# Depthwise convolution with a channel gate: a unit pitch of 272 bytes, and the gate's two layers moved to VectorE around one matmul

## The diff under test

`hi` and `lo` get two words more per unit, so that a unit takes 68 words (272 bytes) in place of 66 (264 bytes); the writers and the windows of the convolution follow. The gate: VectorE multiplies the per-partition sums of the 64 channels by the first layer (4 x 64, a copy of it in each partition) and reduces them to four numbers in each partition; one matmul with ones adds the partitions and leaves the result in all of them; VectorE adds the bias, takes the positive part, multiplies by the second layer (4 numbers for each half) and reduces. ScalarE's sigmoid reads that from SBUF. The setup loads copies of the first layer by DMA.

```diff
@@ -41,6 +41,7 @@
     EDGE = RW * 8
     G = 2
     SL = KW + 1
+    UP = 2 * SL + 2
     SUB = 20 * CW
     TAB = 3 * SUB
     PLACE = (1, 2, 0)
...
-        hi = sb("hi", [P, U * G, SL], f32r)
-        lo = sb("lo", [P, U * G, SL], f32r)
+        hi = sb("hi", [P, U, UP], f32r)
+        lo = sb("lo", [P, U, UP], f32r)
...
-        mean = sb("mean", [C, 1])
-        hid = sb("hid", [R, 1])
-        ones = sb("ones", [P, 1])
+        ones = sb("ones", [P, P])
+        fc1r = sb("fc1r", [P, R, C])
+        fc1b = sb("fc1b", [P, R])
+        fc2r = sb("fc2r", [P, 2, R + 1])
+        prod = sb("prod", [P, R, C])
+        part = sb("part", [P, R])
+        hid = sb("hid", [P, R])
+        prod2 = sb("prod2", [P, 2, R])
+        gsum = sb("gsum", [P, 2])
         cbias = sb("cbias", [P, C])
-        fc2bd = sb("fc2bd", [P, 2])
         ob1 = sb("ob1", [P, 1])
-        fc1b = sb("fc1b", [R, 1])
-        fc1T = sb("fc1T", [C, P])
-        fc2T = sb("fc2T", [R, 2, P])
...
+        def runs(tile, a, z):
+
+            return tile[:, a:z, 0:G * SL].rearrange("p u (g k) -> p u g k", g=G)[:, :, :, 0:KW]
...
-                    nc.gpsimd.tensor_tensor(lo[:, G * a:G * z, 0:KW], xT[:, G * a:G * z],
-                                            hi[:, G * a:G * z, 0:KW].bitcast(f32), ALU.subtract
+                    nc.gpsimd.tensor_tensor(runs(lo, a, z), xT[:, G * a:G * z].rearrange("p (u g) k -> p u g k", g=G),
+                                            runs(hi, a, z).bitcast(f32), ALU.subtract
...
-                    nc.scalar.activation(hi[:, G * a:G * z, 0:KW], xT[:, G * a:G * z], ACT.Copy
-                                         ).then_inc(hi_done, 1)
+                    nc.scalar.activation(runs(hi, a, z), xT[:, G * a:G * z].rearrange("p (u g) k -> p u g k", g=G),
+                                         ACT.Copy).then_inc(hi_done, 1)
...
-                act.wait_ge(se_fc2, 2 * n)
+                act.wait_ge(se_step, 5 * n)
                 for h in range(2):
-                    nc.scalar.activation(gate[:, h:h + 1], ps_se[:, 2 + h:3 + h], ACT.Sigmoid,
-                                         bias=fc2bd[:, h:h + 1]).then_inc(gate_done, 1)
+                    nc.scalar.activation(gate[:, h:h + 1], gsum[:, h:h + 1], ACT.Sigmoid,
+                                         bias=fc2r[:, h, R:R + 1]).then_inc(gate_done, 1)
...
-                             (b1s, col(b1x1)), (fc2b, col(fc2_b)), (fc1s, fc1_w),
-                             (fc1b[:, :], col(fc1_b)), (fc2s, fc2_w),
+                             (b1s, col(b1x1)), (fc2s[:, R:R + 1], col(fc2_b)), (fc2s[:, 0:R], fc2_w),
+                             (fc1r[:, :, :].rearrange("p r c -> p (r c)"), bass.AP(fc1_w.tensor, 0, [[0, P], [1, R * C]])),
+                             (fc1b[:, :], bass.AP(fc1_b.tensor, 0, [[0, P], [1, R]])),
...
             def gate_head(n):
 
                 u = NQ * (n - 1)
-                dve.wait_ge(se_sum, n)
-                nc.vector.tensor_scalar(mean[:, :], ps_se[0:C, 0:1], 1.0 / HW, None, ALU.mult).then_inc(mean_done, 1)
                 dve.wait_ge(evac_done, 2 * NQ * n)
                 dve.wait_ge(vec_evac, 2 * NQ * n)
+                dve.wait_ge(sum_done, 2 * NQ * n)
+
+                nc.vector.tensor_tensor(prod[:, :, :], bass.AP(sums, 0, [[C, P], [0, R], [1, C]]), fc1r[:, :, :], ALU.mult
+                                        ).then_inc(se_step, 1)
+                dve.wait_ge(se_step, 5 * n - 4)
+                nc.vector.reduce_sum(part[:, :], prod[:, :, :], axis=mybir.AxisListType.X).then_inc(se_step, 1)
                 z_in(u, 0, 0, None)
-                dve.wait_ge(se_fc1, n)
-                nc.vector.tensor_scalar(hid[:, :], ps_se[0:R, 1:2], fc1b[:, 0:1], 0.0,
-                                        ALU.add, ALU.max).then_inc(hid_done, 1)
+                dve.wait_ge(se_sum, n)
+                nc.vector.scalar_tensor_tensor(out=hid[:, :], in0=ps_se[:, 0:R], scalar=1.0 / HW, in1=fc1b[:, :],
+                                               op0=ALU.mult, op1=ALU.add).then_inc(se_step, 1)
+                dve.wait_ge(se_step, 5 * n - 2)
+                nc.vector.scalar_tensor_tensor(out=prod2[:, :, :], in0=bass.AP(hid, 0, [[R, P], [0, 2], [1, R]]), scalar=0.0,
+                                               in1=fc2r[:, :, 0:R], op0=ALU.max, op1=ALU.mult).then_inc(se_step, 1)
+                dve.wait_ge(se_step, 5 * n - 1)
+                nc.vector.reduce_sum(gsum[:, :], prod2[:, :, :], axis=mybir.AxisListType.X).then_inc(se_step, 1)
                 z_in(u, 1, 0, None)
                 z_in(u, 0, 1, None)
                 z_in(u, 1, 1, None)
...
-            PER = U * G * SL
+            PER = U * UP
...
-                first = 2 * s * SL + (KW, 0, SL, 1)[r + 1]
-                return bass.AP(src, 32 * c * PER + first, [[PER, 32], [4 * SL, JW], [1, KW]])
+                first = s * UP + (KW, 0, SL, 1)[r + 1]
+                return bass.AP(src, 32 * c * PER + first, [[PER, 32], [2 * UP, JW], [1, KW]])
...
-                    conv_slots(t, 0, True, 0, 6)
-                pe.wait_ge(evac_done, 2 * t)
-                pe.wait_ge(sum_done, 2 * t)
+                    conv_slots(t, 0, True, 0, 14)
+                pe.wait_ge(se_step, 5 * n - 3)
                 need(pe, out_done, 2 * u - 1)
-                mm(ps_se[0:C, 0:1], sums[:, :], ones[:, :], start=True, stop=True).then_inc(se_sum, 1)
+                mm(ps_se[:, 0:R], ones[:, :], part[:, :], start=True, stop=True).then_inc(se_sum, 1)
                 if conv:
-                    conv_slots(t, 0, True, 6, 14)
-                pe.wait_ge(mean_done, n)
-                mm(ps_se[:, 1:2], fc1T[:, :], mean[:, :], start=True, stop=True).then_inc(se_fc1, 1)
-                if conv:
-                    conv_slots(t, 0, True, 14, 22)
-                pe.wait_ge(hid_done, n)
-                for h in range(2):
-                    mm(ps_se[:, 2 + h:3 + h], fc2T[:, h], hid[:, :], start=True, stop=True).then_inc(se_fc2, 1)
-                if conv:
-                    conv_slots(t, 0, True, 22, 36)
+                    conv_slots(t, 0, True, 14, 36)
                 pe.wait_ge(w2_done, 2 * n)
                 mix_quad(u, None)
```

More of the change, by code:

```diff
@@ L112, in conv_se_kernel @@
         b1s = setup(10610, C, 1)
-        fc2b = setup(10612, C, 1)
-        fc1s = setup(10700, R, C)
-        fc2s = setup(10800, C, R)
+        fc2s = setup(10800, C, R + 1)
         w1s = setup(10900, C, 2, 32)
@@ L161, in conv_se_kernel @@
         out_stored = [sem("out_stored%d" % b) for b in range(4)]
+        se_step = sem("se_step")
         se_sum = sem("se_sum")
[L164 to L167, removed]
         gate_done = sem("gate_done")
@@ L290, in _ @@
             nc.gpsimd.memset(stage[0], 0.0).then_inc(stage_zeroed, 1)
-            for ap in (ident, dup_h, dup_o, fc1T[:, :]):
+            for ap in (ident, dup_h, dup_o):
                 nc.gpsimd.memset(ap, 0.0).then_inc(consts_made, 1)
@@ L294, in _ @@
             nc.gpsimd.memset(all1, 1.0).then_inc(consts_made, 1)
-            pool.wait_ge(consts_made, 6)
+            pool.wait_ge(consts_made, 5)
             for ap, pattern in ((ident, [[-1, C]]), (dup_h, [[-32, 2], [0, 4], [-1, 32]]),
@@ L360, in gates @@
             def gates(n):
-                act.wait_ge(se_fc2, 2 * n)
+                act.wait_ge(se_step, 5 * n)
                 for h in range(2):
-                    nc.scalar.activation(gate[:, h:h + 1], ps_se[:, 2 + h:3 + h], ACT.Sigmoid,
-                                         bias=fc2bd[:, h:h + 1]).then_inc(gate_done, 1)
+                    nc.scalar.activation(gate[:, h:h + 1], gsum[:, h:h + 1], ACT.Sigmoid,
+                                         bias=fc2r[:, h, R:R + 1]).then_inc(gate_done, 1)
             col = lambda v: v.rearrange("(c a) -> c a", a=1)
             for dst, src in ((bdw[:, 0:1], col(b7)), (bdw[:, 1:2], col(b5)), (bdw[:, 2:3], col(b3)),
-                             (b1s, col(b1x1)), (fc2b, col(fc2_b)), (fc1s, fc1_w),
-                             (fc1b[:, :], col(fc1_b)), (fc2s, fc2_w),
+                             (b1s, col(b1x1)), (fc2s[:, R:R + 1], col(fc2_b)), (fc2s[:, 0:R], fc2_w),
+                             (fc1r[:, :, :].rearrange("p r c -> p (r c)"), bass.AP(fc1_w.tensor, 0, [[0, P], [1, R * C]])),
+                             (fc1b[:, :], bass.AP(fc1_b.tensor, 0, [[0, P], [1, R]])),
                              (w1s, w1x1[:, :, 0, 0].rearrange("o (h c) -> o h c", h=2))):
                 act.dma_start(dst, src).then_inc(params_loaded, 16)
-            act.wait_ge(consts_made, 5)
-            nc.scalar.activation(gate[:, 0:1], ones[:, :], ACT.Copy).then_inc(act_warm, 1)
+            act.wait_ge(consts_made, 4)
+            nc.scalar.activation(gate[:, 0:1], ones[:, 0:1], ACT.Copy).then_inc(act_warm, 1)
             act.wait_ge(act_warm, 1)
@@ L379, in _ @@
             x_hi(0)
-            act.wait_ge(small_copied, 6)
+            act.wait_ge(small_copied, 4)
             for t in range(NT):
```

(25 more changed lines are left out.)

## What the kernel has to compute

```python
def _dwconv(x, w, b, pad):
    y = jax.lax.conv_general_dilated(x, w, window_strides=(1, 1), padding=[(pad, pad), (pad, pad)], dimension_numbers=('NCHW', 'OIHW', 'NCHW'), feature_group_count=x.shape[1])
    return y + b[None, :, None, None]
...
xm = _dwconv(x, w7, b7, 3) + _dwconv(x, w5, b5, 2) + _dwconv(x, w3, b3, 1)
y = jnp.mean(xm, axis=(2, 3))
y = jax.nn.relu(y @ fc1_w.T + fc1_b)        # fc1_w: 4 x 64
y = jax.nn.sigmoid(y @ fc2_w.T + fc2_b)     # fc2_w: 64 x 4
x_se = xm * y[:, :, None, None]
out = jnp.einsum('nchw,oc->nohw', x_se, w1x1[:, :, 0, 0]) + b1x1[None, :, None, None]
return out + x
```

## Baseline

| | |
|---|---|
| median of 3 runs | 2962.42 us (2960.24 to 2965.75) |
| the profiled execution's own time | 2967.02 us |
| its span in the profile | 2965.2 us |
| TensorE matmuls busy | 2908.7 us (98%) |
| TensorE weight loads busy | 2065.8 us (70%) |
| VectorE busy | 2357.1 us (79%) |
| ScalarE busy | 1388.4 us (47%) |
| GpSimd busy | 1416.3 us (48%) |
| DMA, mean rate | 273 GB/s |
| chain that ended last | PE 95%, DMA 4% |

### Profiler output for the unedited kernel

The page is one execution under the profiler, slowest core; times in us unless marked ns, Lnnn a source line. Parts: engine busy times, 40 slices in busy tenths (PEclk is TensorE's granted clock), DMA queues, the critical chain, the costliest instruction groups (busy, mean ns, idle before and its releaser), DMA issues.

```text
span 2965.2 us, 104418 instructions
## 1 busy us (share of the span) xinstructions
PE 2908.7 (98%) x45200; PEld 2065.8 (70%) x45200; DVE 2357.1 (79%) x4184; ACT 1388.4 (47%) x3107; POOL 1416.3 (48%) x1040
## 2 busy tenths in 40 slices
PE   8999999999999999999999999999999999999986
PEld 6877777777777777777777767777777777777731
DVE  6678788788888888888887888878888888888876
ACT  4654544544544445445445445444454454454410
POOL 5654544545545445445454454454454454554510
PEclk9999999999999999999999999999999999999975
DMA  4379999999999999999999999999999999999989
GB/s 144 134 224 285 279 284 284 280 281 280 286 281 281 286 277 285 278 282 287 277 283 284 281 284 282 284 278 283 277 287 282 279 287 278 283 287 277 284 238 304
DMA packets 122101, 809.13 MB, mean 273 GB/s; under 512 B 21574, under 2 KB 23622, under 8 KB 23622
## 3 DMA queue, kind: packets, MB, share of 16 engines
q1 hardware_dynamic: 121414, 808.03, 91.2%
q10 hardware_dynamic: 576, 0.02, 0.0%
HBM read 538.22 MB, written 269.75 MB: 272 GB/s over the span
## 4 chain that ended last, share of the span: by engine, by line
PE 95%; DMA 4%; SPq 0%; DVE 0%; ACT 0%; issue 0%; DVEq 0%; ACTq 0%
PE ps_conv L593 77%; PE ps_mix L611 15%; PE ps_mix L593 2%; DMA out_dram<-xres 1%; DMA out_dram<-xin 1%; DMA xin<-in_x_dram 1%; SPq L235 0%; DMA xres<-in_x_dram 0%; DVE xres L453 0%; PE ps_mix L629 0%; DMA box_scratch<-Y 0%; SPq L242 0%; PE ps_mix L634 0%; PE ps_mix L625 0%; DVE Y L398 0%; DMA Y<-in_L_conv_w_dram 0%
## 5 line engine op out<-in xcount | busy, mean ns | idle before, releaser
L308 POOL TENSOR_TENSOR lo<-xT,hi 128x1088 fp32r<-128x1088 f32 (+1 forms) x512 | 1149.7, 2272 | 503.3 <-PE ps_conv L593 487.4
L333 ACT ACTIVATE hi<-xT 128x1088 fp32r<-128x1088 f32 (+1 forms) x512 | 543.2, 1092 | 1234.0 <-DVE xT L435 1230.8
L593 PE MATMUL ps_conv<-hi,whi 32*128 32x512 f32 x11904 | 817.5, 417 | 4.2 <-ACT hi L333 3.2
L593 PEld LDWEIGHTS ps_conv<-hi,whi 32*128 32x128 f32 x11904 | 591.2, 186 | 303.1 <-ACT Y L350 193.6
L593 PE MATMUL ps_conv<-hi,wlo 32*128 32x512 f32 x11904 | 796.8, 408 | 0.0
L593 PE MATMUL ps_conv<-lo,whi 32*128 32x512 f32 x11904 | 791.9, 408 | 0.0
L453 DVE SCALAR_TENSOR_TENSOR xres<-ps_mix,ob,xres 128x1024 f32<-128x1024 f32 x496 | 614.0, 1280 | 119.7 <-PE ps_mix L611 105.2
L593 PEld LDWEIGHTS ps_conv<-lo,whi 32*128 32x128 f32 x11904 | 624.1, 186 | 122.0
L593 PEld LDWEIGHTS ps_conv<-hi,wlo 32*128 32x128 f32 x11904 | 614.8, 186 | 125.5
L316 POOL TENSOR_TENSOR wlo<-boxes,whi 128x160 fp32r<-128x160 f32 x512 | 260.1, 529 | 917.5 <-PE ps_conv L593 819.1
L508 DVE TENSOR_SCALAR Y<-ps_conv,cbias 128x512 f32<-128x512 f32 x496 | 349.8, 747 | 401.0 <-PE ps_conv L593 401.0
(11 more groups left out here) (68 smaller groups left out, 335.7 us busy)
## 6 DMA issues: line engine op xcount, KB each, us to landing
xin<-in_x_dram SPq DMA_DIRECT2D x256, 1024.0 KB, 5.2
xres<-in_x_dram SPq DMA_DIRECT2D x496, 512.0 KB, 7.4
out_dram<-xres SPq DMA_DIRECT2D x496, 512.0 KB, 5.8
xin<-in_x_dram SPq DMA_DIRECT2D x16, 512.0 KB, 9.9
out_dram<-xin SPq DMA_DIRECT2D x16, 512.0 KB, 10.7
boxes<-box_scratch SPq DMA_DIRECT2D x16, 80.0 KB, 1.9
box_scratch<-Y SPq DMA_DIRECT2D x1, 1120.0 KB
box_scratch<-Y SPq DMA_DIRECT2D x1, 160.0 KB
```

The source lines that it names most:

```text
L308: nc.gpsimd.tensor_tensor(lo[:, G * a:G * z, 0:KW], xT[:, G * a:G * z], hi[:, G * a:G * z, 0:KW].bitcast(f32), ALU.subtract).then_inc(lo_d ...
L333: nc.scalar.activation(hi[:, G * a:G * z, 0:KW], xT[:, G * a:G * z], ACT.Copy).then_inc(hi_done, 1)
L593: last = mm(bank(c, par, mix), taps(w, c, par, r, s), windows(src, c, r, s), start=(k == 0), stop=(k == LAST))
```

## A guess before measuring

The prediction took TensorE to bound the kernel wherever the change acts. It subtracted the gate's 13 us (0.86 us in each of 15 steps) and nothing for the pitch: 2962 - 13 = 2949 us, range 2926 to 2957.

## Measured

The kernel now needs 1.7% less time.

| | before | after |
|---|---|---|
| median, 4 runs each | 2964.09 us (2960.24 to 2966.94) | 2913.45 us (2911.63 to 2913.70) |
| after / before | | 0.9829, 95% interval 0.9812 to 0.9846 |
| the profiled execution's own time | 2967.02 us | 2911.63 us |
| span in its profile | 2965.2 us | 2909.8 us |
| TensorE matmuls busy | 2908.7 us | 2853.3 us |

The account below looks back on a forecast made before the run.

Parts of the forecast that it names:

- TensorE bounds the kernel wherever the change acts: Middle of the run: TensorE never idle, at full clock; a step of one quad of channels takes what its matmuls take.
- one narrow band: Convolution slots starting on a unit or four bytes off: 391 to 412 ns, least to median, so nothing expected from the pitch.
- a gain that it did not count: Starts of the runs TensorE reads: if alignment matters after all, a gain left out of the sum; no size given.
- One full-width matmul is left; it costs 0.5 us, and 0.86 us an image is saved, 13 us: Step with the gate: one matmul at 0.5 us replaces four costing 1.36 us; 0.86 us saved in each of 15 steps.
- the old gate's 1.36 us: Step with the gate, 12.44 us against 11.08 plain: four gate matmuls each make the convolution's four small row tiles drain.
- A short wait may eat a few tenths in some images: Gate's matmul on TensorE: partial sums ready near 1419.9 us, about when slot 14 is done at 1420.0; a few tenths lost.
- The passes: VectorE in the gate: four passes more, two of 256 elements; add finished at 1419.17, partial sums ready near 1419.9 us.
- The strongest way to the other side: VectorE passes take twice the estimate: matmul waits 0.7 us, next step's data 0.5 us later; loss 0.34 us an image, 2967 us.

## Review

### Why the forecast of 2949 us missed the 2913.45 us

The main cause of the outcome: TensorE reads the convolution's windows in runs of 32 float32 numbers (128 bytes), and a slot (four matmuls, each on 32 rows of the array) takes longer when its runs don't start at a multiple of 16 bytes. A window begins in one of three units, at word 0, 1, 32 or 33 of it. At the pitch of 264 bytes the middle unit lies 8 bytes off, and the slots that start at its word 0 or 32 took 263 ns against 238 ns for the aligned ones; at 272 bytes it is aligned, and they take 232 ns. That makes each plain step (one without the gate) 10.91 us in place of 11.08. The new pitch with the old gate took 2923.20 us against 2962.66 us before. With the pitch left at 264 bytes and only the middle unit's windows moved by 8 bytes, the same kernel went from 2950.95 to 2905.53 us.

Point by point:

- "TensorE bounds the kernel wherever the change acts" held: the chain that ended last is 96% TensorE after the change, and both savings, in the slots and at the gate, came out in the time. They add up nearly: 39.5 us for the pitch alone and 11.7 us for the gate alone, 50.6 us for both.
- The forecast put the new pitch at nothing, because the durations of single matmuls lay in one narrow band, 391 to 412 ns from least to median: this is the step that failed. Alone, the new pitch took 39.5 us off. The band was part of the effect, and it was read wrongly: least to median covers only the faster half of the matmuls. Sorted by where their runs start, the median durations in the kernel before were 395 ns on a multiple of 16 bytes, 411 at 4 bytes off, 413 at 12 and 423 at 8, so that the slowest class lay above the band, and the forecast spoke of the first two alone. With every run on a multiple of 16 bytes, least and median are 384 and 388 ns. The durations were not looked at one class of slots at a time, which would have tested the argument. Two things made the spread look small. The duration of one matmul overlaps its neighbours, so that 20 to 30 ns must be set against some 250 ns from slot to slot, where they are a tenth. And it counts in 36 slots of each of 256 steps: 20 ns on a third of them is already 61 us. The forecast named alignment as a gain that it did not count; with the 39.5 us in it, its sum would have left its range, which ended at 2926 us.
- "One full-width matmul is left; it costs 0.5 us, and 0.86 us an image is saved, 13 us": nearly right for the gate by itself, which took 11.7 us off at the old pitch (2962.66 to 2950.95 us); there the step with the gate was 0.58 us longer than a plain one. With the new pitch it was 0.78 us longer, and the gate brought some 10 us (2923.20 to 2913.45 us), of which 6.9 are in the first two steps of the 15 images, 0.46 us each, where the old pitch gave 0.69 us.
- The forecast split the old gate's 1.36 us in 0.42 for the sums, 0.51 for the first layer and 0.43 for the second. The starts of the slots bear out the first two (0.41 and 0.52 us), but put only 0.14 us at the second layer's matmuls; the other 0.30 us lies between the last slot and the 1x1 convolution. It went away with the new gate too, so the sum held, but for a reason that it did not have; what held TensorE there is not shown.
- "A short wait may eat a few tenths in some images": in the changed kernel it is about 0.13 us in 14 of 15 images, and 0.5 us in the first. The passes were set too low: the multiply of 256 elements takes 0.56 us and the reduction 0.42 us, where about 0.7 us was forecast for both. The matmul starts 146 ns after the end of the reduction in 14 of the 15 images. From the start of slot 13 (counted from 0) to that of slot 14, between which it stands, are 769 ns (median over the images), against 642 ns with the old gate's first-layer matmul at the same place and the same pitch. At the old pitch they are 682 and 676 ns, so hardly a wait: slot 13 starts 53 ns later in the step there. With all runs aligned it starts earlier still, the step with the gate stays at 11.67 us against 10.43 us for a plain one, and the trace shows TensorE idle 0.22 us for the partial sums and 0.27 us for the gated weights.
- The strongest way to the other side, that VectorE's passes delay the next step's data and make the kernel slower, did not come about. What the steps lose behind the gate's matmul is small: the 1x1 convolution of the step with the gate takes 2.01 us from its start to the next step, in place of 1.91, and the step after it 11.03 us in place of 10.91. The forecast had neither, and whether VectorE is the cause is not shown; in the later step the time is lost between the last slot and the 1x1 convolution.

On the reading side there is a page that names a size. The Trainium skill, page "SBUF — State Buffer", section "Specifications (TRN2)", gives SBUF lines of 16 bytes and says that each crossing to a new line costs something. The runs agree with the size: a multiple of 16 is what separates 231 from 251 to 263 ns, and a unit that starts at 272 bytes, which is 16 more than a multiple of 32, is as fast as one at 0. As an estimate by that page: a run of 128 bytes touches 8 lines when it starts on one and 9 when it doesn't, and 9/8 of 231 ns is 260 ns. That estimate is the same for every start off a multiple, while the runs show 251 to 257 ns at 4 bytes off, 256 at 12 and 263 at 8; so the size of 16 bytes is borne out, and why 8 bytes off is the slowest stays open.

A rival for the 62 ns per matmul of a slot (250 / 4) would have been a floor of the engine's own dispatch, which no layout could lower. The Trainium skill, page "TensorE: Matmul & The Clock Gate", section "Step-by-step: what each phase is for", has about 62 ns per matmul for one way of decoding. The runs speak against such a floor here: with all runs aligned four matmuls take 230.7 ns, 57.7 ns each.

What stays open: why the slots that kept their alignment moved too with the pitch (those on a multiple of 16 from 238 to 232 ns, those 4 bytes off from 251 to 257 ns), and why the old pitch with the middle unit's windows shifted gives 10.88 us a step and the new pitch 10.91. The slots overlap, so a slow one may spill into its neighbour; this was not tried apart. The profiled executions before and after also differ by 6.6 us behind the start of the convolution's last matmul (121.4 and 114.8 us from there to the end); over the traces of all six kernels that part lies between these two, and no theory is offered for it.

### What to carry to other kernels

When matmuls in small row tiles stream windows of short runs, look at where each window's runs start modulo 16 bytes, and pad the pitch so that as many as possible start on a multiple; here two words of padding per unit were worth 1.3%, and the slots that still start 4 bytes off would be worth up to 4% more (a kernel that reads every run aligned, and so computes something else, was 114 us faster). Don't judge such an effect by how narrow a band of durations is, and don't take least to median for the whole band: multiply its width by the count, or split the matmuls into the classes that the layout makes. When small matmuls are taken off TensorE, time the VectorE passes that feed the one left, and put it behind the slot at which they are done.

### What the runs showed that was not expected

- The start of a run changes the speed of a float32r matmul in 32-row tiles: 230.7 ns a slot with all starts on 16 bytes, 250.9 to 256.6 at 4 bytes off, 256.0 at 12, 263.2 at 8.
- The cost of one full-width matmul between the row tiles: from slot 13 to slot 15 there were 682 + 339 = 1021 ns with it, in the new gate at the old pitch, and 262 + 237 = 499 ns in a plain step. So it cost 0.52 us, though it has four columns. The old gate's first-layer matmul, with one column, stood at the same place and cost as much (676 + 341 ns).
- A median over mixed classes can rise while the work gets faster: 412 to 415 ns for the matmuls of `hi` and `wlo`, while their mean fell from 408 to 405 ns and their step by 0.17 us.
